# A seventh quad of edges built from raw node rows, and the batch statistics loaded ahead of the weights in a two-layer graph convolution

### Which function is being tuned?

```python
def _cgconv(x, src, dst, edge_attr, Wf, bf, Ws, bs, gamma, beta, rmean, rvar):
    z = jnp.concatenate([x[dst], x[src], edge_attr], axis=-1)
    msg = jax.nn.sigmoid(z @ Wf + bf) * jax.nn.softplus(z @ Ws + bs)
    n = x.shape[0]
    summed = jax.ops.segment_sum(msg, dst, num_segments=n)
    cnt = jax.ops.segment_sum(jnp.ones((dst.shape[0],), x.dtype), dst, num_segments=n)
    out = summed / jnp.maximum(cnt, 1.0)[:, None]
    out = (out - rmean) * jax.lax.rsqrt(rvar + BN_EPS) * gamma + beta
    return out + x
...
h = jnp.maximum(_layernorm(x, axis=-1), 0.0)
x = x + _cgconv(_cgconv(h, ..., layer 1), ..., layer 2)
```

### What was edited?

One more quad (the seventh) is taken from raw rows, so the sizes of the raw buffers, their statistics, their normalisation, transposition and products grow from 24 tiles to 28, and layer 1 gathers from `b_table` from quad 7 on. The load of `bn` is issued ahead of the three loads of the weights and has its own semaphore. The small product that spreads the flag (`worst`) stands in front of the 17th product of the tables and no longer the 13th, and VectorE computes statistics of four raw quads before it waits for that product. The second quad's products also wait for the seventh raw quad, whose transposition uses the same bank.

```diff
-R = 6
+R = 7
 RAW = R * TQ
...
+        bn_loaded = sem("bn_loaded")
...
-        IDX_LOADS, W_LOADS = 3 * 16, 4 * 16
+        IDX_LOADS, W_LOADS = 3 * 16, 3 * 16
...
+            sp.dma_start(bn[:].rearrange("p l k -> p (l k)"), bn_in).then_inc(bn_loaded, 16)
             sp.dma_start(w_node[:].rearrange("p l s j f -> p (l s j f)"), w_node_in).then_inc(w_in, 16)
             sp.dma_start(w_edge[P - FE:P].rearrange("p l j f -> p (l j f)"), w_edge_in).then_inc(w_in, 16)
             sp.dma_start(bias[:].rearrange("p l j f -> p (l j f)"),
                          bias_in[None, :].to_broadcast((P, 2 * Z))).then_inc(w_in, 16)
-            sp.dma_start(bn[:].rearrange("p l k -> p (l k)"), bn_in).then_inc(w_in, 16)
...
             for i in range(2 * CH):
-                if i == CH // 2:
+                if i == 16:
                     copied_out(4)
                     pe.wait_ge(worst_ready, 1)
...
                         if n == 1:
                             pe.wait_ge(raw_back[2], 1)
                             pe.wait_ge(raw_back[3], 1)
+                            pe.wait_ge(raw_back[6], 1)
...
-            dve.wait_ge(w_in, W_LOADS)
+            dve.wait_ge(bn_loaded, 16)
             nc.vector.tensor_scalar(bn_tmp[:, :, 0], bn[:, :, 3], BN_EPS, None, ALU.add).then_inc(var_ready, 1)
...
-            dve.wait_ge(worst_spread, 1)
-            nc.vector.tensor_reduce(flag[0:1, :], ps_s[1][0:1, 0:P], AX.X, ALU.max).then_inc(flag_ready, 1)
...
-            for q in range(R - 2):
+            for q in range(R - 3):
                 raw_statistics(q)
+            dve.wait_ge(worst_spread, 1)
+            nc.vector.tensor_reduce(flag[0:1, :], ps_s[1][0:1, 0:P], AX.X, ALU.max).then_inc(flag_ready, 1)
+            raw_statistics(R - 3)
```

### What does the profiler show before the change?

One profiled execution on the slowest core, in us unless ns is written; L12 is line 12 of the kernel. 1 busy time (PEld: TensorE's weight loads), 2 busy tenths in 40 slices (PEclk: granted clock), 3 DMA queues, 4 the chain that ended last, 5 costly groups with the idle time before them and its releaser, 6 DMA issues. The chain is left out here.

```text
span 1022.8 us, 18296 instructions
## 1 busy us (share of the span) xinstructions
PE 783.2 (77%) x3918; PEld 627.4 (61%) x3918; DVE 794.3 (78%) x1733; ACT 763.7 (75%) x1286; POOL 744.5 (73%) x812
## 2 busy tenths in 40 slices
PE   3888778787787879798858777777777778777766
PEld 2767667666665656576637665656666556665555
DVE  7759999998877877888847777777677777776776
ACT  4858999998877776778637777777777777777765
POOL 7577777777777777777467777777777777777773
PEclk9989999999889997989777979797787888888997
DMA  7966787887667676768457666666666666666672
GB/s 195 300 184 203 204 209 205 219 211 212 195 197 202 199 202 183 220 189 228 143 153 187 192 186 182 186 187 187 183 185 188 190 187 192 184 192 189 189 194 75
DMA packets 121607, 197.10 MB, mean 193 GB/s; under 512 B 26849, under 2 KB 71446, under 8 KB 121494
## 3 DMA queue, kind: packets, MB, share of 16 engines
q0 software_dynamic: 37152, 100.98, 36.1%
q1 hardware_dynamic: 68902, 69.60, 23.2%
q10 hardware_dynamic: 15440, 25.31, 8.1%
HBM read 181.07 MB, written 14.71 MB: 191 GB/s over the span
## 5 line engine op out<-in xcount | busy, mean ns | idle before, releaser
L677 PE MATMUL ps_z<-right,left 128*128 128x256 f32 x1564 | 465.0, 447 | 123.0 <-ACT left L864 111.3
L536 POOL DMA_INDIRECT work<-b_table,src_i x384 | 363.5, 947 | 125.0 <-issue 114.6
L677 PEld LDWEIGHTS ps_z<-right,left 128*128 128x128 f32 x1564 | 328.1, 220 | 197.8 <-ACT left L864 130.0
L536 POOL DMA_INDIRECT gath_high<-b_table,src_i x374 | 354.0, 946 | 116.4 <-issue 112.7
L879 ACT ACTIVATE work<-work 128x1024 f32<-128x1024 f32 x196 | 206.7, 1055 | 197.4 <-DVE work L1125 178.5
L704 PEld LDWEIGHTS ps_s<-hot,msg 128*128 128x128 f32 x1564 | 225.6, 209 | 143.6 <-DVE msg L1146 136.6
L704 PE MATMUL ps_s<-hot,msg 128*128 128x64 f32 x1564 | 235.4, 295 | 90.0 <-DVE msg L1146 89.6
L1125 DVE TENSOR_TENSOR work<-ps_z,work 128x1024 f32<-128x1024 f32 x96 | 117.1, 1220 | 79.0 <-DMA work<-b_table,src_i 69.8
L1125 DVE TENSOR_TENSOR work<-ps_z,gath_high 128x1024 f32<-128x1024 f32 x94 | 114.2, 1214 | 75.9 <-DMA gath_high<-b_table,src_i 57.2
L1134 DVE SCALAR_TENSOR_TENSOR ps_t<-ps_t,work 128x512 f32<-128x512 f32 x196 | 136.2, 695 | 12.6 <-issue 5.1
L1146 DVE TENSOR_TENSOR msg<-work,ps_t 128x512 f32<-128x512 f32 x196 | 133.4, 680 | 12.1
(11 more groups left out here) (125 smaller groups left out, 367.0 us busy)
## 6 DMA issues: line engine op xcount, KB each, us to landing
left<-in_edge_t SPq DMA_DIRECT2D x196, 128.0 KB
right<-a_table SPq DMA_DIRECT2D x392, 64.0 KB
dst_b<-in_dst_row ACTq DMA_DIRECT2D x193, 128.0 KB
work<-b_table,src_i POOLq DMA_INDIRECT x384
gath_high<-b_table,src_i POOLq DMA_INDIRECT x374
b_table<-stage SPq DMA_DIRECT2D x21, 128.0 KB
a_table<-stage SPq DMA_DIRECT2D x21, 128.0 KB
b_table<-work SPq DMA_DIRECT2D x4, 640.0 KB, 3.9
```

The source lines that it names most:

```text
L536: nc.gpsimd.indirect_dma_start(gath(slot(m))[:, k, :], None, b_tables[l], bass.IndirectOffsetOnAxis(ap=src_i[:, t:t + 1], axis=0)).then_in ...
L677: mm = nc.tensor.matmul(ps_z[m % 2][:, k, :], left[:, m % ES, k * P:(k + 1) * P], right[:, m % ES, k // TG, :], start=True, stop=not from_raw)
```

### How long did it take before?

| | |
|---|---|
| time, median of 3 (lowest to highest) | 1025.32 us (1024.54 to 1026.08) |
| the profiled execution: its own time, its span | 1024.65 us, 1022.8 us |
| busy share of the span: PE, DVE, ACT, POOL | 77%, 78%, 75%, 73% |
| mean granted clock of TensorE | 0.884 |
| gathers from `b_table` | 384 and 374, mean 947 and 946 ns each |

### Did it help?

New time over old: 0.9925, so faster.

| | before | after |
|---|---|---|
| median (lowest to highest) | 1024.93 us (1024.34 to 1026.08, 4 executions) | 1017.21 us (1016.97 to 1018.25, 4 executions) |
| ratio, with its 95% interval | | 0.9925 (0.9908 to 0.9942) |
| profiled execution: span | 1022.8 us | 1015.2 us |
| busy share PE, DVE, ACT, POOL | 77%, 78%, 75%, 73% | 76%, 79%, 75%, 73% |

The change took 7.7 us, or 0.75%, off the kernel; the forecast was 6.1 us off, 1019.2 us, with a range whose low end was 1017.4 us.

A forecast was written before the change was run, and what follows sets the result against it. The prediction took GpSimd's back-to-back gathers to bound layer 1: 1025.3 us less 5.0 us for four gathers and 1.2 us for the head gives 1019.1 us, stated as 1019.2 us, with a range of 1017.4 to 1022.4 us.

The forecast's parts named there:

- the passage between the layers: Between layer 1 and layer 2: the low end of the range, 1017.4 us, included a little saved here.
- The head gives 1.2 us, at most 1.9 us: Before layer 1's loop: without the 2.03 us statistics wait, the first gather comes up to 1.9 us earlier; 1.2 us counted.
- GpSimd sets the pace of layer 1: Layer 1 loop: GpSimd's gathers run back to back at 1.25 us each, 5.0 us a quad, from 40.85 us.
- Four gathers less are worth 5.0 us: Layer 1 loop: four gathers leave GpSimd's train, 4 x 1.25 = 5.0 us less.
- The four raw gathers fit into GpSimd's idle time: Head: the four added raw gathers fit into the 8.3 us that GpSimd idles until the table has landed.
- VectorE's additional work leaves the loop's start where it was: Head: 1.05 us of normalisations and a 0.67 us copy eat the earlier start; loop begins near 62.7 us.
- The loop of layer 1 can follow: Layer 1 loop: VectorE has slack to catch up, since it waits tens of us later on.
- The moved product of the flag plays no part: Head: moving the flag's product touches only waits that another wait follows; no saving was counted for it.
- Layer 2 stays as it is: Layer 2: it gathers everything and its time does not change.
- its strongest way to slower: Head and layer 1: late seventh-quad rows delay the loop's start by several us, never made up; near 1028 us.

### Why the prediction missed its range, and what of it held

The main cause of the measured outcome is that GpSimd's train of gathers sets the time of layer 1, and that the change made it four gathers shorter and closed the gap in front of it. Between the traces of before and after, the way from the first gather from the table to the last one of layer 1 fell from 458.10 to 453.10 us, and the first one moved from 40.85 to 38.09 us. Together that is 7.76 us; the whole span fell by 7.60 us, since the rest of the kernel gave 0.16 us back.

The forecast was 1019.2 us, with a range from 1017.4 to 1022.4 us, and 1017.21 us were measured. Of the miss of 2.0 us, 0.4 us is the base (the forecast started from 1025.3 us, the median of three; the median of the four executions of before is 1024.93 us), 0.1 us is rounding, and 1.5 us is in the terms. With the right base the low end would have been 1017.0 us and the measured time inside, so that the range was left at all hangs on the base. The low end also held 1.0 us for the passage between the layers, which gave 0.4 us. The step that failed is the worth of the head.

*The head gives 1.2 us, at most 1.9 us.* This is the term that was mis-sized: the prediction said that the first gather would come up to 1.9 us earlier, of which 1.2 us were counted, and in the two traces it came 2.76 us earlier (38.09 us, and 38.12 us in a second trace of the change, against 40.85 us). The prediction took the wait for the batch statistics, 2.03 us, as the bound of what its removal can bring. Three things act instead. First, the reciprocal behind that wait moved by 2.51 us: 1.9 us are the wait, as forecast, and 0.6 us come from the statistics of the node rows, which were done earlier in this execution (their last step starts at 11.59 us and not at 12.18 us) and belong to no wait of the change; in the second trace of the change they were late, and the reciprocal ran at 13.48 us. Second, the chain behind became 1.31 us shorter, most of it because TensorE came to its full pace sooner: the first eight product rows of the tables took 1.89 us and not 2.58 us. The traces' own record of the granted clock begins, with the full clock, at 24.37 and 25.81 us in the two kernels with late statistics and nothing else for TensorE to do, and at 16.72 to 20.12 us in the five with early statistics; at these places the rows become short (a row of a transpose from some 420 to 272 ns, a row of a product from 634 to 379 ns). With useless products put ahead of the transposes, from 4.18 us on, that record begins at 10.40 us, and the first four transposes took 1.04 us (272 ns a row) and not 1.94 us (425 ns a row), which shows that it is TensorE's pace and not the data. Third, of 3.82 us by which the stores moved and 3.3 us by which their landing did, the first gather could take only 2.76 us, since the raw gathers hold GpSimd until 37.8 us.

How much of this is in the times, and not only in the traces, stays open. The early statistics by themselves brought 1.6 us (0.1 to 3.1 us) in one kernel and 1.2 us (0.2 to 2.2 us) in another, which is about the forecast's 1.2 us, though their profiled executions had the first gather at 36.59 and 38.11 us. The seventh quad and the statistics, each alone, add up to 6.1 to 6.5 us, and the whole change measured 7.7 us on one occasion and 6.8 us on another; the intervals overlap. So the kernel times alone don't show that the head is worth more than was forecast. One reading is that the kernel before starts its table gathers when the table lands, which moves (in six traces the last store landed 4.5 to 6.1 us after its issue, and the first gather was at 42.74 us in a kernel with the same wait), while the change starts them when the raw gathers end (38.09 and 38.12 us, with heads that differ by 1.0 us), and so is rid of the late landings. The change's executions lie within 2.5 us of each other, four on each of two occasions, those of the kernel before within 6.4 us in 16; the fewer executions explain part of that. This reading is argued, not shown.

*GpSimd sets the pace of layer 1.* The prediction read that from its only wait, 0.3 us of issue before nearly every gather. It held, and two kernels show it together. With the seventh quad alone, four gathers leave the train while their raw gathers fit into its gap, and the kernel took 4.9 us less. With an eighth quad added to the change there is no gap left, a raw gather replaces a table gather in the train, and the kernel took 1018.65 us against 1017.70 us for the change beside it. The eighth quad alone would not tell GpSimd from another engine as the one that sets the pace; it does show that a raw quad isn't worth 5 us by itself. The Trainium skill, page "Perfetto Trace Analysis", section "Identifying the Most-Contended Engine", ranks VectorE, ScalarE and GpSimd by occupancy, the share of time in which they execute, and takes the highest as the one to improve first. Here this case's profile differs: after the change GpSimd's busy share is 73%, below VectorE's 79% and ScalarE's 75%, and it sets the pace, because 0.3 us of every 1.25 us are issue and aren't counted as busy. The measurement decides.

*Four gathers less are worth 5.0 us.* Right to the tenth: 5.00 us between the traces, and with the seventh quad alone the kernel took 0.9952 of the time before, 4.9 us less (interval 3.1 to 6.9 us).

*The four raw gathers fit into GpSimd's idle time.* Right. With the seventh quad alone 5.2 us of idle time were left in front of the table gathers. With the whole change the raw gathers fill all of the gap.

*VectorE's additional work leaves the loop's start where it was.* The first `z` started at 62.66 us before and at 62.70 us after, so the forecast 62.7 us was met, but by luck and not by the sum it gave. VectorE stood 6.5 us in waits for raw rows that GpSimd had yet to fetch, which the prediction didn't count at all, and its last work ahead of the first `z` ended at 59.49 us and not at 56.55 us; on the other side TensorE made the first quad's products faster. The clock shows in the profile's busy times by stretch of before and of after (us of the stretch; busy us of PE, PEld, DVE, ACT, POOL, each with its number of instructions; granted clock; DMA share; GB/s):

```profile
44.00:50.00 6.00, 3.03 (x14) 2.25 (x14) 5.93 (x22) 4.86 (x11) 4.48 (x6) 1.00 1.01 322
...
58.00:62.00 4.00, 4.00 (x11) 3.20 (x10) 0.00 (x0) 0.47 (x2) 3.09 (x4) 0.51 0.84 208
```

```profile
44.00:50.00 6.00, 4.61 (x10) 3.19 (x10) 4.56 (x15) 4.29 (x9) 4.47 (x6) 0.50 0.80 241
...
58.00:62.00 4.00, 3.02 (x14) 2.72 (x15) 1.49 (x4) 0.92 (x2) 2.98 (x4) 1.00 0.71 172
```

Before, the granted clock was 0.51 in the stretch of the first quad's products, behind a pause of TensorE, and VectorE waited 6.1 us for them; after, it was at half in the products of the second table (44 to 50 us), and 1.00 in those of the first quad, for which VectorE waited 3.2 us. Two errors of some 3 us cancelled. Neither reaches the end, since the loop has slack: VectorE still waited 24 us for gathered rows in layer 1.

*The loop of layer 1 can follow.* Right: those waits fell from 28.7 to 24.4 us and did not vanish. *The moved product of the flag plays no part*: with the product at its old place the first store of the table still came 3.45 us earlier. *Layer 2 stays as it is*: 487.79 and 487.89 us from its first to its last gather.

What the prediction called its strongest way to slower, a late seventh quad that delays the loop for good, was partly seen: the raw rows did come late and VectorE did wait, but the loop made it up. With an eighth quad it came true in part: the loop began at 68.95 us, and GpSimd once waited 2.3 us for a slot.

### What carries over to other kernels?

Find the engine whose work never pauses but for its issue, and count what a change takes out of that train and how much earlier it starts: the sum of the two is the forecast, whatever the busy shares say. When a second limit stands close behind the first (here the raw gathers end at 37.8 us, half a us behind the last recorded landing of the table at 37.3 us), further gains in the head bring nothing, and once the gap is full another piece of work moved into it costs as much as it saves. The length of a wait that is removed is no upper bound for what comes behind it, since what stands behind it may run at a different pace: here the chain from the reciprocal to the first store took 10.59 us and not 11.90 us. And a forecast is only as good as its base: a median of three executions was 0.4 us off that of four, twice what this forecast missed its range by.

### What did the runs show of the hardware that was not expected?

TensorE ran its first transposes and products in the head at about half the later pace: four transposes in 1.94 us before, 425 ns a row, against 1.04 us and 272 ns a row where the engine had been kept busy since 4.2 us. The granted clock that the busy times by stretch give for 14 to 26 us is 1.00 in both kernels, but nothing was recorded for the beginning of it: the clock record starts at 24.37 us before and at 19.46 us after, with the full clock. So the 1.00 ahead of that is no measurement, and the durations are. The Trainium skill, page "TensorE: Matmul & The Clock Gate", section "What's actually happening", says that the throttled state is the default and that activity releases it, 1.2 and 2.4 GHz; the factor of 1.9 between the two durations agrees with that.

The place at which the full clock came wasn't the same in each head: 24.37 and 25.81 us in the two with late statistics, 16.72, 18.70, 19.46, 19.50 and 20.12 us in the five with early ones. That is up to 9.1 us apart, while TensorE's first transposes lie within 3.0 us of each other (13.43 to 16.45 us). Why the one moved by more than the other isn't shown.

The landing of a table that was just stored moves as well: from the issue of the last store to its last landing it took 4.5 to 6.1 us in the six traces that show it.
